# Ten more weight buffers in the last expert phase, and the output scaling moved ahead of the low-part subtraction

## The chip, the cores and the metric

The kernel runs on one core of a Trainium2 chip. The metric is the device time of one execution in microseconds, as the median of several runs. Engines are named as in the profile: PE is TensorE, with PEld for its weight loads, DVE is VectorE, ACT is ScalarE, POOL is GpSimd, and SP is SyncE, which only starts DMAs here (SPq in the rows).

## The reference, cut to what matters

```python
x = x + layernorm(attention(layernorm(x)))   # 2048 tokens x 128, 16 heads of 8, sigmoid scores, gates
x = x + layernorm(experts(layernorm(x)))
# experts(): logits = xn @ router; the two best of 8 experts by softmax weight
# for e in 8: out += comb[:, e] * (silu(clip(xn @ gate_e, -10, 10)) * (xn @ up_e)) @ down_e
# one shared expert without a weight is added, of width 128 (each of the 8 has width 512)
```

Everything is float32 at the interface. The expert products are made from float16 halves: each operand is a high part and a low part, and three matmuls (high x high, high x low, low x high) stand for one.

## The kernel before

The 2048 tokens are taken in four blocks of 512. Attention runs over block i while the experts of block i-1 are worked in between its rounds. After attention of the last block (i = 3) there is nothing left to hide behind: the experts of the fourth block (`NB` = 4, called "late" in the code) run alone. That is the tail.

For each block the router sorts tokens by expert into 15 tiles (`NT`) of 128 rows. The rows go to memory by an indirect DMA (`scatter`), come back as tiles (`load_tiles`), and each tile is then one *unit*; unit 0 is the shared expert over all 512 tokens, and unit u (1 to 15) works on tile u-1. A unit's steps are:

- PE `gate` into one bank, DVE clips it (`hidden` part 0, L1274), ACT takes the sigmoid (`silu`, L636)
- PE `up`, DVE multiplies clipped gate and up (`hidden` part 2, L1281), POOL multiplies that by the sigmoid (L584)
- in the tail ACT casts the product to float16, the high part (`hidden_high`, L652); DVE subtracts the high part and so makes the low part (`hidden_low`, L1293)
- PE `hidden_out` multiplies by the down weights; DVE scales the result (`outputs`, L1312; L1307 for unit 0), and SP saves it (`save_y`, L480)

In the tail the order on PE in iteration u is gate(u), down product of unit u-3 (`LAG` = 3), turning of the next tile (L854), up(u). The order on DVE in iteration u is clip(u), low part of unit u-2, output of unit u-3, product(u). PE waits in `late_out` only for the low part of its own unit and for the bank. After the 16 units come the drain (`drain`: three outputs and two low parts), the gather of the rows (L569), their weighted sum, a layer norm, and the store.

The weights of a tile's expert are fetched by SP per tile: 512 KB of gate and up weights into a ring of three buffers (`gu_ring`, L459) and 256 KB of down weights into a ring of five (`dn_ring`, L464). SP waits for the `up` of three tiles before to reuse a gate/up buffer and for the down product of five tiles before to reuse a down buffer. In its program the loads of tiles 0 and 1 stand ahead of the tile loads (L473) and a store (L484), those of tiles 2 to 14 behind them; from tile 6 on each load of tile t is followed by the save of the output of tile t-6, for which SP waits until DVE has scaled it.

The buffers `kT` (keys), `vg` (gated values) and `res` (sigmoids) serve attention alone and stand unused in the tail.

Of the kernel before, what the change touches and what calls it, by code (L numbers as in the profile page):

```python
# [23 lines left out]
D = 128  # L24
# [7 lines left out]
NB = T // TB  # L32
ST = T // P
E = 8
F = 512
FC = F // P
NQKV = 3 * D + H
NT = 15
NU = NT + 1
WE = 2 * F + FC * D  # L40
GS, DS = 3, 5
ROUNDS = NG * ST
LAG = 3
# [7 lines left out]
F16 = mybir.dt.float16  # L51
# [59 lines left out]
def build(nc, x, wqkv, vecs, consts, ident16, wo, router, gu, down, out):  # L111
    ctx = ExitStack()
    with ctx:  # L113
        def sb(name, shape, dt=F32):
            return ctx.enter_context(nc.sbuf_tensor(name, shape, dt))

        def sem(name):
            return ctx.enter_context(nc.semaphore(name))
# [9 lines left out]
        vg = sb("vg", [P, ST, H, HD])  # L128
# [14 lines left out]
        gu_ring = sb("gu_ring", [P, GS, 4 * F], F16)  # L143
        dn_ring = sb("dn_ring", [P, DS, 2 * FC * D], F16)
# [56 lines left out]
        kT = sb("kT", [P, NG, T], F16)  # L201
        res = sb("res", [P, 2, G, TB])

        NQK = 2 * SUB * H
        with ExitStack() as pro_ctx:
            def scratch(name, shape, dt=F32):
                return pro_ctx.enter_context(nc.sbuf_tensor(name, shape, dt))
# [4 lines left out]
            lnb_all = scratch("lnb_all", [P, P])  # L212
            ssq = scratch("ssq", [P, NQK])
            rn = scratch("rn", [P, NQK])
            rn_t = scratch("rn_t", [P, NQK])
            gk_prod = scratch("gk_prod", [P, H, HD])
# [14 lines left out]
        gu_dram = nc.dram_tensor("gu_dram", (E, P, 4 * F), F16).ap()  # L231
        dn_dram = nc.dram_tensor("dn_dram", (E, P, 2 * FC * D), F16).ap()
# [41 lines left out]
        tile_turned = sem("tile_turned")  # L274
        gu_loaded = [sem(f"gu_loaded{n}") for n in range(GS)]
        dn_loaded = [sem(f"dn_loaded{n}") for n in range(DS)]
        y_ready = sem("y_ready")
        y_saved = sem("y_saved")
        y_gathered = sem("y_gathered")
# [20 lines left out]
        av_mm = sem("av_mm")  # L300
# [10 lines left out]
        gate_mm = sem("gate_mm")  # L311
        up_mm = sem("up_mm")
# [10 lines left out]
        def late(i):  # L323

            return i == NB

        def gate_bank(i, u):
            return S[:, 0, :] if late(i) and u % 2 else GB[:]

        def up_bank(i, u):  # L330
            return (S[:, 1, :] if u % 2 else UB) if late(i) else GB[:]

        def shared_bank(i):
            return UB if late(i) else GB[:]

        def y_bank(i, u):

            return ((OB if u % 2 else AV[:]) if late(i) else GB[:])[:, 0:D]

        def tile_bank(i, t):  # L340
            return S[:, 2 + t % 2, :].bitcast(F16)[:, 0:2 * P] if late(i) else GB[:].bitcast(F16)[:, (2 + t % 2) * 2 * P:(3 + t % 2) * 2 * P]

        def turned_with(u):

            return (0, 1) if u == 0 else tuple(range(u + 1, min(u + 2, NT)))
# [9 lines left out]
        def scale(n):  # L355
            return scl[:, n:n + 1]
# [49 lines left out]
        def wait(eng, s, value):  # L406

            if not isinstance(value, int) or value > 0:
                eng.wait_ge(s, value)
# [5 lines left out]
        def _(sp):  # L415
# [35 lines left out]
            def load_weights(i, t):  # L451

                m = (i - 1) * NT + t
                e = sp.value_load(tile_e[0:1, t:t + 1], min_val=0, max_val=E - 1)
                if m >= GS:

                    n = m - GS
                    sp.wait_ge(up_mm, n // NT * NU + n % NT + 2)
                sp.dma_start(gu_ring[:, m % GS, :], gu_dram[bass.ds(e, 1)].rearrange("o p n -> p (o n)")).then_inc(gu_loaded[m % GS], 16)  # L459
                if m >= DS:  # L460

                    n = m - DS
                    sp.wait_ge(down_mm, n // NT * NU + n % NT + 2)
                sp.dma_start(dn_ring[:, m % DS, :], dn_dram[bass.ds(e, 1)].rearrange("o p n -> p (o n)")).then_inc(dn_loaded[m % DS], 16)  # L464

            def load_tiles(i, n):

# [237 lines left out]
        def _(pe):  # L705
# [84 lines left out]
            def free(readers):  # L790

                for s, value in readers:
                    wait(pe, s, value)
# [63 lines left out]
            def three_passes(bank, w_hi, w_lo, v_hi, v_lo, first=True, last=True):  # L857
                for n, (w, v) in enumerate(((w_hi, v_hi), (w_hi, v_lo), (w_lo, v_hi))):
                    mm = nc.tensor.matmul(bank, w, v, start=first and n == 0, stop=last and n == 2)  # L859
                return mm  # L860

            def expand(bank, u, m, w):

                if u == 0:
                    g = gu_shared[:].rearrange("p (h w n) -> p h w n", h=2, w=2)
                    return three_passes(bank, g[:, 0, w, :], g[:, 1, w, :], xn_hi[:], xn_lo[:])
                g = gu_ring[:, m % GS, :].rearrange("p (h w n) -> p h w n", h=2, w=2)
                v = xT[:, (u - 1) % 3, :]
                for c in range(FC):
                    f = slice(c * P, (c + 1) * P)  # L870
                    mm = three_passes(bank[:, f], g[:, 0, w, f], g[:, 1, w, f], v[:, 0:P], v[:, P:2 * P])
                return mm

            def gate(i, u, readers):

                n, m = (i - 1) * NU + u, (i - 1) * NT + u - 1
                free(readers)
                if u == 0:
                    pe.wait_ge(xn_ready, i * 3)
                    pe.wait_ge(weights_split, E + 1)  # L880
                else:
                    pe.wait_ge(tile_turned, m + 1)
                    pe.wait_ge(gu_loaded[m % GS], (m // GS + 1) * 16)
                expand(gate_bank(i, u), u, m, 0).then_inc(gate_mm, 1)
                return [(gate_clipped, n + 1)]

            def up(i, u, readers):

                n, m = (i - 1) * NU + u, (i - 1) * NT + u - 1
                free(readers)  # L890
                expand(up_bank(i, u), u, m, 1).then_inc(up_mm, 1)
                return [(prod_ready, n + 1)]

            def shared_out(i, readers):
# [11 lines left out]
            def hidden_out(i, u, readers):  # L906

                n, m = (i - 1) * NU + u, (i - 1) * NT + u - 1
                free(readers)
                pe.wait_ge(hid_split, n + 1)  # L910
                pe.wait_ge(dn_loaded[m % DS], (m // DS + 1) * 16)
                w = dn_ring[:, m % DS, :].rearrange("p (h c d) -> p h c d", h=2, c=FC)
                for c in range(FC):
                    t = slice(c * P, (c + 1) * P)
                    mm = three_passes(y_bank(i, u), hid_hi[:, u % LAG, t], hid_lo[:, u % LAG, t], w[:, 0, c, :], w[:, 1, c, :],
                                      c == 0, c == FC - 1)
                mm.then_inc(down_mm, 1)
                return [(y_ready, n + 1)]
# [93 lines left out]
            for u in range(NU):  # L1012
                n = (NB - 1) * NU + u
# [15 lines left out]
        def _(dve):  # L1029
# [265 lines left out]
            def tile_copied(i, t):  # L1295

                dve.wait_ge(tile_mm, (i - 1) * NT + max(t + 1, 2))
                if t >= 3:

                    dve.wait_ge(up_mm, (i - 1) * NU + t - 1)  # L1300
                v.tensor_copy(xT[:, t % 3, :], tile_bank(i, t)).then_inc(tile_turned, 1)  # L1301

            def outputs(i, u):

                dve.wait_ge(down_mm, (i - 1) * NU + u + 1)
                if u == 0:
                    v.tensor_scalar(acc, shared_bank(i).rearrange("p (s d) -> p s d", s=SUB), scale(S_OUT), None, ALU.mult).then_inc(y_ready, 1)  # L1307
                    return
                if u == 1:

                    wait(dve, y_saved, (i - 1) * NT * 16)
                v.tensor_scalar(y_out[:, u - 1, :], y_bank(i, u), scale(S_OUT), None, ALU.mult).then_inc(y_ready, 1)  # L1312
# [9 lines left out]
            def unit_part(i, u, part):  # L1322
                if part == 0:
                    hidden(i, u, 0)
                elif part == 1:

                    if not late(i):
                        for t in turned_with(u):
                            tile_copied(i, t)
                        if u > LAG:  # L1330
                            outputs(i, u - LAG)
                    if u >= 2:
                        hidden_low(i, u - 2)
                    if u == LAG or u > LAG and late(i):
                        outputs(i, u - LAG)
                else:
                    hidden(i, u, 2)
# [96 lines left out]
            def rounds(i, experts):  # L1434
                for k in range(ROUNDS):
                    if experts:
# [15 lines left out]
                        for u in range(NU):  # L1452
                            for part in (0, 1, 2):
                                if unit_round(u, part) == k:
                                    unit_part(i, u, part)
# [90 lines left out]
```

## Time and profile before

| | before |
|---|---|
| median of 3 runs | 738.81 us (736.51 to 739.65) |
| profiled execution, own time | 737.3 us |
| its span | 734.6 us |
| PE busy | 617.4 us (84%) |
| ACT busy | 566.3 us (77%) |
| DVE busy | 418.1 us (57%) |
| POOL busy | 160.2 us (22%) |

The span runs from the first to the last instruction; 2.7 us of the execution's own time lie outside it. Shares are averages over stages with different limits: attention, up to about 626 us, is a stage of its own, and the change is in the stage behind it.

### The profile page before, as it was taken

What the parts mean: (1) busy time and instruction counts of PE and PEld (TensorE: products, weight loads), DVE (VectorE), ACT (ScalarE), POOL (GpSimd) and SP (SyncE); (2) the same over time, 40 slices, a digit from 0 to 9 for tenths busy, and PEclk for the clock granted to TensorE, in tenths of its full rate; (3) what the DMA queues carried; (4) which work ended last, traced back from release to release, by engine and by line L of the source; (5) the groups of instructions that cost most, each with busy time, mean ns of one, the idle gap of its engine ahead of it and who ended that gap; (6) DMA issues with size and microseconds to landing.
All of it is one profiled execution on the core that took longest, in us unless ns stands there. A gap on an engine that the chain in (4) does not pass through costs nothing. (4 is left out here: it accounts for less than half of the span.)

```text
span 734.6 us, 15277 instructions
## 1 busy us (share of the span) xinstructions
PE 617.4 (84%) x5928; PEld 255.2 (35%) x5928; DVE 418.1 (57%) x1107; ACT 566.3 (77%) x661; POOL 160.2 (22%) x149
## 2 busy tenths in 40 slices
PE   3587999999999999999999999999999999217840
PEld 2452211112223444442234444422344444107730
DVE  6875185910654555526765555367655553687953
ACT  1579899998999888889998888899988888004520
POOL 1122000000041222240412222314122223143442
PEclk9999999999999999999999999999999999758985
DMA  8600001610035444210364442103634421039921
GB/s 323 226 29 30 29 9 53 267 65 9 1 116 190 127 140 141 81 55 12 119 201 125 144 141 80 45 21 115 195 111 153 140 73 44 15 115 303 296 91 36
DMA packets 47639, 82.02 MB, mean 112 GB/s; under 512 B 5456, under 2 KB 25168, under 8 KB 47568
## 3 DMA queue, kind: packets, MB, share of 16 engines
q1 hardware_dynamic: 45088, 76.31, 32.1%
q0 software_dynamic: 2048, 4.20, 1.9%
q8 instruction: 47, 0.77, 0.4%
q10 hardware_dynamic: 432, 0.54, 0.3%
q14 instruction: 24, 0.20, 0.1%
HBM read 64.59 MB, written 16.45 MB: 110 GB/s over the span
## 5 line engine op out<-in xcount | busy, mean ns | idle before, releaser
L662 ACT ACTIVATE res<-S 128x1024 f32<-128x1024 f32 x348 | 349.3, 1068 | 27.5 <-PE S L772 14.1
L786 PE MATMUL AV<-res,vg 128*8 128x512 f32 x2048 | 310.4, 596 | 2.4 <-DVE coll L1160 2.4
L662 ACT ACTIVATE res<-UO 128x1024 f32<-128x1024 f32 x164 | 175.3, 1069 | 11.6 <-PE S L772 11.0
L584 POOL TENSOR_TENSOR work<-work 128x512 f32<-128x512 f32 x64 | 81.6, 1275 | 262.6 <-DVE work L1281 262.5
L772 PE MATMUL S<-qT,kT 32*128 32x512 f16 x696 | 103.4, 386 | 2.3 <-ACT res L662 2.0
L859 PE MATMUL GB<-xT,gu_ring 128*128 128x128 f16 x1164 | 81.8, 220 | 12.3 <-DVE work L1281 4.7
L636 ACT ACTIVATE work<-work,scl 128x512 f32<-128x512 f32 x64 | 46.6, 728 | 50.7 <-DVE work L1274 50.7
L859 PEld LDWEIGHTS GB<-xT,gu_ring 128*128 128x128 f16 x1164 | 65.5, 98 | 46.1 <-DVE work L1281 15.0
L556 POOL DMA_INDIRECT xs_dram<-xrow,slot x32 | 31.2, 974 | 211.2 <-DVE slot L1261 202.7
L1274 DVE TENSOR_SCALAR work<-GB,scl 128x512 f32<-128x512 f32 x56 | 45.3, 809 | 55.5 <-PE GB L859 55.5
L772 PEld LDWEIGHTS S<-qT,kT 32*128 32x128 f16 x696 | 25.7, 91 | 132.8 <-ACT res L662 79.0
L786 PEld LDWEIGHTS AV<-res,vg 128*8 128x8 f32 x2048 | 37.9, 87 | 79.4 <-ACT res L662 34.7
L772 PE MATMUL UO<-qT,kT 32*128 32x512 f16 x328 | 63.6, 384 | 0.0
L1293 DVE TENSOR_TENSOR hid_lo<-work,hid_hi 128x512 f16<-128x512 f32 x64 | 52.1, 814 | 3.2 <-ACT hid_hi L652 1.6
L1281 DVE SCALAR_TENSOR_TENSOR work<-work,scl,GB 128x512 f32<-128x512 f32 x48 | 35.8, 747 | 23.5 <-PE GB L859 22.6
L859 PE MATMUL GB<-dn_ring,hid_hi 128*128 128x128 f16 x360 | 35.4, 220 | 6.4 <-DVE work L1274 3.5
L1432 DVE TENSOR_SCALAR gate_q<-GB 128x512 f32<-128x512 f32 x16 | 11.1, 692 | 52.1 <-PE GB L802 52.1
L1301 DVE COPY xT<-GB 128x256 f16<-128x256 f16 x45 | 12.8, 291 | 45.7 <-PE GB L854 45.7
L569 POOL DMA_INDIRECT y_tok<-ys_dram,slot x32 | 30.5, 953 | 33.8 <-DMA ys_dram<-work 25.3
L772 PEld LDWEIGHTS UO<-qT,kT 32*128 32x128 f16 x328 | 15.4, 90 | 61.0 <-ACT res L662 38.0
L859 PEld LDWEIGHTS GB<-dn_ring,hid_hi 128*128 128x128 f16 x360 | 25.9, 98 | 21.2 <-DVE work L1274 10.4
L859 PE MATMUL GB<-dn_ring,hid_lo 128*128 128x128 f16 x180 | 32.5, 219 | 0.0
(230 smaller groups left out, 635.7 us busy)
## 6 DMA issues: line engine op xcount, KB each, us to landing
gu_ring<-gu_dram SPq DMA_DIRECT2D x60, 512.0 KB, 3.8
dn_ring<-dn_dram SPq DMA_DIRECT2D x60, 256.0 KB, 3.3
work<-in_gu SPq DMA_DIRECT2D x8, 512.0 KB, 10.7
gu_dram<-gu_ring SPq DMA_DIRECT2D x8, 512.0 KB, 2.6
ys_dram<-work SPq DMA_DIRECT2D x60, 64.0 KB, 2.6
work<-in_down SPq DMA_DIRECT2D x8, 256.0 KB, 11.2
dn_dram<-dn_ring SPq DMA_DIRECT2D x8, 256.0 KB, 2.9
work<-xs_dram SPq DMA_DIRECT2D x4, 448.0 KB, 4.8
```

Of the source, the lines that this page charges most:

```text
L556: nc.gpsimd.indirect_dma_start(xs_dram, bass.IndirectOffsetOnAxis(ap=slot[:, i % 2, n * SUB + j:n * SUB + j + 1], axis=0), xrow[:, j, :], ...
L569: nc.gpsimd.indirect_dma_start(y_tok[:, n, j, :], None, ys_dram, bass.IndirectOffsetOnAxis(ap=slot[:, i % 2, n * SUB + j:n * SUB + j + 1], ...
L584: nc.gpsimd.tensor_tensor(hid[u % 2], prod[u % 2], sg[u % 2], ALU.mult).then_inc(hid_ready, 1)
L636: nc.scalar.activation(sg[c % 2], gate_c[c % 2], ACT.Sigmoid, scale=scale(S_SIG)).then_inc(sg_ready, 1)
L662: nc.scalar.activation(res[:, k % 2, 2 * half:2 * half + 2, :].rearrange("p h t -> p (h t)"), score_banks(i, k, half).rearrange("p h t -> ...
L772: mm = nc.tensor.matmul(banks[:, j % 2, :], kT[r, g, s * P:(s + 1) * P], qT[r, g, :], start=True, stop=True)
L786: mm = nc.tensor.matmul(AV[32 * j:32 * j + HD, :], vg[:, s, G * g + j, :], res[:, k % 2, j, :], start=s == 0, stop=s == ST - 1)
L859: mm = nc.tensor.matmul(bank, w, v, start=first and n == 0, stop=last and n == 2)
L1274: v.tensor_scalar(gate_c[u % 2], gate_bank(i, u), scale(S_HI), scale(S_LO), ALU.min, ALU.max).then_inc(gate_clipped, 1)
L1281: v.scalar_tensor_tensor(out=prod[u % 2], in0=gate_c[u % 2], scalar=scale(S_PROD), in1=up_bank(i, u), op0=ALU.mult, op1=ALU.mult).then_inc ...
L1293: v.tensor_tensor(hid_lo[:, u % LAG], hid[u % 2], hid_hi[:, u % LAG], ALU.subtract).then_inc(hid_split, 1)
L1301: v.tensor_copy(xT[:, t % 3, :], tile_bank(i, t)).then_inc(tile_turned, 1)
```

## The change

In the tail, tiles 3 to 8 get their gate/up weights in six places of their own, four in `kT` and two in the second half of `res`, and tiles 5 to 8 get their down weights in four places in `vg`. Each has its own semaphore. SP waits once, at tile 3, until the last attention product is done. Tiles behind these return to the rings, with the tile number shifted by six and four; the ring waits then look at tiles 0 to 2 (done long before) and for gate/up of tiles 12 to 14 at tiles 9 to 11. The number of DMAs, their sizes and their order on SP stay as they were.

On DVE the tail's iteration u becomes clip(u), output of unit u-3, low part of unit u-2, product(u). The drain is as it was, and so are the blocks before the last.

```diff
+        kT_rows, res_rows, vg_rows = kT[:].rearrange("p g t -> p (g t)"), res[:].rearrange("p n g t -> p (n g t)").bitcast(F16), vg[:].rearrange("p s h d -> p (s h d)").bitcast(F16)
+        gu_more = [kT_rows[:, n * 4 * F:(n + 1) * 4 * F] for n in range(4)] + [res_rows[:, n * 4 * F:(n + 1) * 4 * F] for n in (2, 3)]
+        dn_more = [vg_rows[:, n * 2 * FC * D:(n + 1) * 2 * FC * D] for n in range(4)]
...
+        def gu_place(i, t):
+
+            m, n = (i - 1) * NT + t, t - GS
+            if late(i) and n >= 0:
+                if n < len(gu_more):
+                    return gu_more[n], gu_extra[n], 16
+                m = (i - 1) * NT + t - len(gu_more)
+            return gu_ring[:, m % GS, :], gu_loaded[m % GS], (m // GS + 1) * 16
...
+                if late(i) and t == GS:
+
+                    sp.wait_ge(av_mm, NB * ROUNDS)
+                more_gu, more_dn = (len(gu_more), len(dn_more)) if late(i) else (0, 0)
+                to, loaded, _ = gu_place(i, t)
+                if m >= GS and not (more_gu and GS <= t < GS + more_gu):
+
+                    n = m - GS - (more_gu if GS <= t - more_gu < 2 * GS else 0)
                     sp.wait_ge(up_mm, n // NT * NU + n % NT + 2)
...
-                    pe.wait_ge(gu_loaded[m % GS], (m // GS + 1) * 16)
-                expand(gate_bank(i, u), u, m, 0).then_inc(gate_mm, 1)
+                    pe.wait_ge(*gu_place(i, u - 1)[1:])
+                expand(gate_bank(i, u), u, i, 0).then_inc(gate_mm, 1)
...
+                    if late(i) and u >= LAG:
+                        outputs(i, u - LAG)
                     if u >= 2:
                         hidden_low(i, u - 2)
-                    if u == LAG or u > LAG and late(i):
+                    if u == LAG and not late(i):
                         outputs(i, u - LAG)
```

`dn_place` is `gu_place` for the down weights, with `DS`, `dn_more`, `dn_extra`, `dn_ring` and `dn_loaded`.

## Rows read from the trace of the kernel before

**Rows 1.** Busy time per stretch of the tail; the columns are named in the head.

```profile
core 0: us, PE busy (x) PEld busy (x) DVE busy (x) ACT busy (x) POOL busy (x), PEclk, DMA share, GB/s
670.00:680.00 10.00, 8.66 (x150) 8.17 (x146) 10.00 (x14) 5.32 (x11) 4.77 (x4) 1.00 0.88 289
...
690.00:700.00 10.00, 8.13 (x135) 7.42 (x132) 10.00 (x15) 5.63 (x12) 4.86 (x4) 1.00 0.94 293
```

**Rows 2.** The chain that ended last, one of its repeats: start, us, what.

```profile
687.77 0.94 issue
688.71 0.34 DVE work L1312
689.05 0.66 DVE work L1281
689.71 0.73 DVE work L1274
690.44 0.04 DVEq L1280
690.47 0.10 DVE hid_lo L1293
```

**Rows 3.** Timeline of DVE, POOL and PE around unit 10: start, us, instruction.

```profile
687.54 1.25 DVE L1293 TENSOR_TENSOR hid_lo<-work,hid_hi 128x512 f16<-128x512 f32 x1
688.89 0.27 PE L859 MATMUL UO<-dn_ring,hid_hi 128*128 128x128 f16 x2
688.97 0.73 DVE L1281 SCALAR_TENSOR_TENSOR work<-work,scl,S 128x512 f32<-128x512 f32 x1
689.63 0.80 DVE L1274 TENSOR_SCALAR work<-GB,scl 128x512 f32<-128x512 f32 x1
689.67 0.83 PE L859 MATMUL UO<-xT,gu_ring 128*128 128x128 f16 x12
689.78 1.27 POOL L584 TENSOR_TENSOR work<-work 128x512 f32<-128x512 f32 x1 [1.54 <-DVE work L1281]
690.35 1.25 DVE L1293 TENSOR_TENSOR hid_lo<-work,hid_hi 128x512 f16<-128x512 f32 x1
691.52 0.34 DVE L1312 TENSOR_SCALAR work<-UO,scl 128x128 f32<-128x128 f32 x1
691.78 0.73 DVE L1281 SCALAR_TENSOR_TENSOR work<-work,scl,UO 128x512 f32<-128x512 f32 x1
```

**Rows 4.** L1293 over the whole kernel: duration in ns, least, median and most.

```profile
L1293 DVE TENSOR_TENSOR hid_lo<-work,hid_hi x64: 677/693/1260, 232.3 to 709.0; 128x512 f16<-128x512 f32 x64
```

**Rows 5.** Timeline of the drain, DVE and POOL.

```profile
706.50 0.68 DVE L1293 TENSOR_TENSOR hid_lo<-work,hid_hi 128x512 f16<-128x512 f32 x1
706.66 1.65 POOL L584 TENSOR_TENSOR work<-work 128x512 f32<-128x512 f32 x1 [1.54 <-DVE work L1281]
707.10 0.34 DVE L1312 TENSOR_SCALAR work<-UO,scl 128x128 f32<-128x128 f32 x1
710.71 0.35 DVE L1312 TENSOR_SCALAR work<-UO,scl 128x128 f32<-128x128 f32 x1 [0.76 <-PE UO L859]
```

**Rows 6.** Timeline around unit 3, where the shared expert's output is scaled.

```profile
669.53 0.80 DVE L1274 TENSOR_SCALAR work<-S,scl 128x512 f32<-128x512 f32 x1
670.29 0.22 PE L859 MATMUL UO<-dn_shared,hid_lo 128*128 128x128 f16 x1
671.43 0.74 DVE L1307 TENSOR_SCALAR work<-UO,scl 128x512 f32<-128x512 f32 x1
```

**Rows 7.** Timeline of the SP queue and of a gate product that waited for weights.

```profile
663.13 0.36 SPq L459 DMA_DIRECT2D gu_ring<-gu_dram  x1
688.63 0.34 SPq L459 DMA_DIRECT2D gu_ring<-gu_dram  x1
694.42 0.83 PE L859 MATMUL GB<-xT,gu_ring 128*128 128x128 f16 x12 [1.10 <-DMA gu_ring<-gu_dram]
```

**Rows 8.** DMA traffic from 660 to 712 us: queue, packets, MB, share.

```profile
q1 hardware_dynamic: 7902, 12.40, 72.5%
```

**Rows 9.** Issue to landing of the tail's gate/up loads: least, median, most.

```profile
DMA to landing us min/median/max: 3.5/4.7/5.6
```

More of the change, by code:

```diff
@@ L276, in build @@
         dn_loaded = [sem(f"dn_loaded{n}") for n in range(DS)]
+        gu_extra = [sem(f"gu_extra{n}") for n in range(len(gu_more))]
+        dn_extra = [sem(f"dn_extra{n}") for n in range(len(dn_more))]
         y_ready = sem("y_ready")
@@ L341, in tile_bank, with dn_place @@
             return S[:, 2 + t % 2, :].bitcast(F16)[:, 0:2 * P] if late(i) else GB[:].bitcast(F16)[:, (2 + t % 2) * 2 * P:(3 + t % 2) * 2 * P]
+        def gu_place(i, t):
[5 more added lines that the diff above has]
+            return gu_ring[:, m % GS, :], gu_loaded[m % GS], (m // GS + 1) * 16
+        def dn_place(i, t):
+            m, n = (i - 1) * NT + t, t - DS
+            if late(i) and n >= 0:
+                if n < len(dn_more):
+                    return dn_more[n], dn_extra[n], 16
+                m = (i - 1) * NT + t - len(dn_more)
+            return dn_ring[:, m % DS, :], dn_loaded[m % DS], (m // DS + 1) * 16
         def turned_with(u):
@@ L454, in load_weights @@
                 e = sp.value_load(tile_e[0:1, t:t + 1], min_val=0, max_val=E - 1)
-                if m >= GS:
-                    n = m - GS
+                if late(i) and t == GS:
[4 more added lines that the diff above has]
+                    n = m - GS - (more_gu if GS <= t - more_gu < 2 * GS else 0)
                     sp.wait_ge(up_mm, n // NT * NU + n % NT + 2)
-                sp.dma_start(gu_ring[:, m % GS, :], gu_dram[bass.ds(e, 1)].rearrange("o p n -> p (o n)")).then_inc(gu_loaded[m % GS], 16)
-                if m >= DS:
-                    n = m - DS
+                sp.dma_start(to, gu_dram[bass.ds(e, 1)].rearrange("o p n -> p (o n)")).then_inc(loaded, 16)
+                to, loaded, _ = dn_place(i, t)
+                if m >= DS and not (more_dn and DS <= t < DS + more_dn):
+                    n = m - DS - (more_dn if DS <= t - more_dn < 2 * DS else 0)
                     sp.wait_ge(down_mm, n // NT * NU + n % NT + 2)
-                sp.dma_start(dn_ring[:, m % DS, :], dn_dram[bass.ds(e, 1)].rearrange("o p n -> p (o n)")).then_inc(dn_loaded[m % DS], 16)
+                sp.dma_start(to, dn_dram[bass.ds(e, 1)].rearrange("o p n -> p (o n)")).then_inc(loaded, 16)
             def load_tiles(i, n):
@@ L860, in three_passes, with expand @@
                 return mm
-            def expand(bank, u, m, w):
+            def expand(bank, u, i, w):
                 if u == 0:
@@ L866, in expand @@
                     return three_passes(bank, g[:, 0, w, :], g[:, 1, w, :], xn_hi[:], xn_lo[:])
-                g = gu_ring[:, m % GS, :].rearrange("p (h w n) -> p h w n", h=2, w=2)
+                g = gu_place(i, u - 1)[0].rearrange("p (h w n) -> p h w n", h=2, w=2)
                 v = xT[:, (u - 1) % 3, :]
@@ L890, in up @@
                 free(readers)
-                expand(up_bank(i, u), u, m, 1).then_inc(up_mm, 1)
+                expand(up_bank(i, u), u, i, 1).then_inc(up_mm, 1)
                 return [(prod_ready, n + 1)]
@@ L910, in hidden_out @@
                 pe.wait_ge(hid_split, n + 1)
-                pe.wait_ge(dn_loaded[m % DS], (m // DS + 1) * 16)
-                w = dn_ring[:, m % DS, :].rearrange("p (h c d) -> p h c d", h=2, c=FC)
+                pe.wait_ge(*dn_place(i, u - 1)[1:])
+                w = dn_place(i, u - 1)[0].rearrange("p (h c d) -> p h c d", h=2, c=FC)
                 for c in range(FC):
```

## The prediction

> **What bounds the kernel now.** Both edits touch only the experts of the last block, so the view to open first is the busy time by stretches over the tail. The reader is to see that from 670 to 700 us DVE is busy 10.00 of every 10 us, PE 8.1 to 8.7, POOL under 5, ACT under 6, and that the DMA engines are at 0.88 to 0.94 with 289 to 293 GB/s; PE's granted clock is 1.00, the level of 2.4 GHz [rows 1]. So two things are near their limit there, DVE and DMA. The chain of waits, read next, says which one sets the end: it repeats one pattern per unit, clip, a touch of the low part, 0.94 us of "issue", output scaling, product, with no DMA and no PE in it [rows 2]. The timeline then shows what the 0.94 us is. The low part (L1293) starts at 690.35 and lasts 1.25 us, where over the kernel its median is 0.693 [rows 3, 4]. It ends at 691.60. POOL's multiply (L584) started at 689.78 and ended at 691.05, 0.55 us earlier [rows 3]. In the unit before, the low part had the same 1.25. In the drain the low part got in 0.16 us ahead of POOL; it then took 0.68, and POOL 1.65 instead of 1.27 [rows 5]. So the two exclude each other: a low part that arrives while POOL works is held until POOL is done and needs 0.55 us more. DVE's "busy" 10.00 contains about 0.56 us per unit of standing.
>
> The cycle that sets the tail is therefore: product starts at 688.97, ends 689.70; POOL starts 0.08 later, works 1.27; low part ends 0.55 after POOL; output scaling starts 0.08 before that end; next product 0.26 later, at 691.78. That is 0.73 + 0.08 + 1.27 + 0.55 - 0.08 + 0.26 = 2.81 us, the distance 691.78 - 688.97 [rows 3].
>
> **The order on DVE.** Moved: 12 output scalings of 128x128 (units 1 to 12, in iterations 4 to 15) and the one of 128x512 (unit 0, iteration 3). Nothing is added or removed. In the new order the scaling starts where the low part starts now, at 0.73 us after the clip, and the low part 0.26 us later. Against the row of unit 10: POOL has then still 691.05 - 690.61 = 0.44 us to go, so the low part still ends 0.55 after POOL, and the product follows at once. The cycle loses the 0.26 and nothing else: 2.55 us. POOL's 1.27 stays in it; what is late next is POOL again, for DVE's own four steps need only 0.66 + 0.73 + 0.26 + about 0.61 = 2.26 us.
>
> Does the scaling itself run beside POOL? The drain has it: at 707.10 it took 0.34 us in the middle of POOL's 1.65, as long as it takes elsewhere; the clip, the same kind of instruction, overlaps POOL in each unit at 0.80 [rows 3, 5]. I take 0.34 and no delay. The Trainium skill (SBUF — State Buffer, "Who interferes with whom") names `tensor_scalar` among the DVE instructions that can take the port pair shared with GpSimd; the scaling is one. If it did so here the move would bring nothing; the row at 707.10 speaks against it, and I keep it as a rival.
>
> Iteration 3: the scaling of unit 0 could start at 669.53 + 0.73 = 670.26, but its last matmul ends at 670.51 [rows 6]. It would start near 670.6, run 0.74, overlap 0.08 with the low part, and that one (0.69) ends at 671.95; the product follows at 671.87. Now the scaling starts at 671.43 and the product 0.66 later, 672.09. Gain 0.22.
>
> Sum: 12 x 0.26 + 0.22 = 3.3 us. From product(15) on (two low parts, three outputs, to the last scaling at 710.71 [rows 5]), then gather, sum and store, the order is unchanged and moves as a block.
>
> **What the move adds as a wait.** Output u-3 waits for PE's down product of u-3, and behind it on DVE stand the low part and the product, on which POOL, ACT and PE wait. Now that product starts 0.10 after the low part's end (688.89 against 688.79), and needs 0.83: done near 689.72, while DVE takes it at 691.52, 1.8 us of slack [rows 3]. In the new order the scaling comes 1.3 us after the low part's end (0.66 + 0.73 - 0.08), the result 0.93 after it: slack 0.38. PE's own round (down product and turning 0.78, two products of 12 matmuls at 0.67 each, as 0.83 less the overlap) is 2.12 of 2.55, 0.43 more. A gate product may thus come 0.8 us late before DVE feels it. Today one comes 1.10 us late for want of weights [rows 7] and costs nothing; in the new order it would cost 0.3.
>
> **The ten places.** They change when SP may issue. Tiles 2, 3, 4... no longer wait for `up` of three tiles before, so from 663.13 [rows 7] on tiles 2 to 6 go out at SP's own pace. From tile 7 on SP is held by the save that stands before each load (output of tile t-7, scaled in iteration t-3), so the load leads its gate by almost four units instead of two: about 7.7 us against a landing of 3.5 to 5.6 [rows 9]. Tiles 12 to 14 again wait for `up` of three tiles before: lead 2 x 2.55 = 5.1, plus the 0.8 tolerance makes 5.9, just over the longest landing. On the path this edit costs or brings 0 by itself today, since DVE hides the late weights; it is cover for the first edit. The wait on the last attention product was met at 626 us and costs nothing; SP's issue work, under 2.1 us per tile, fits in 2.55.
>
> Can DMA carry it? The stretch moves 12.40 MB [rows 8]; the last tile's gate/up weights have about 11.6 MB ahead of or in them (less the last down weights and the last saves). The nearest row for a rate is 293 GB/s at a share of 0.94, thus 312 at full share [rows 1]. From 660.5: 37.2 us, 697.7, with about 1 us to land 698.7. Gate(15) needs them about 3.3 us before today's 702.7, thus 699.4, or 700.2 with the tolerance. It holds at 312. At 293 it lands at 701.1, about 1 to 1.5 late: that is the upper bound of this part within the forecast; the lower is 0.
>
> **Forecast.** Own time 737.3 - 3.3 = 734.0, span 731.3. The profiled execution lies 1.5 below the median of the runs shown, so for a median 738.81 - 3.3 = 735.5.
>
> **Rivals.**
> *Weights late at the end.* DMA does no better than the 293 of its best stretch; the last tiles cost 1.4 us and 1.9 remain: 736.9. For: 0.94 share, and gates that wait. Against: part of that share was waiting on SP's holds.
> *The scaling is held by POOL like the low part.* Then it ends after 691.05, the low part after it, and the product is again near 691.8: no gain, 738.8. Against: 707.10.
> *The cycle loses POOL too.* If DVE fell to its bare 2.26 us, 12 x 0.55 = 6.6 and 0.2: 732.0. Nothing frees POOL's 0.08 + 1.27 from standing between product and low part; against.
> *Slower: the weights become the bound.* All loads crowd behind one another, the gate waits for them, the down product waits behind the gate, and the scaling now holds DVE for it. At 250 GB/s the last weights land at 660.5 + 46.4 + 1 = 707.9, 7.9 us after 700.0, less 3.3: 743.4. It decides (over 0.5% slower) below some 257 GB/s. Against: the stretches already ran at 289 to 293.
>
> **How the numbers follow.** Forecast 0.64, late weights 0.17, scaling held 0.06, POOL gone 0.05, weights the bound 0.08. A measurement can tell about 0.5% (3.7 us) from no change; 3.3 lies just under it. With a scatter of about 1 us between medians, 0.45 of the forecast's chance falls beyond 3.7: 0.29, with the 0.05 that makes 0.34 faster. Slower is the last rival, 0.08; within 0.5% the rest, 0.58. The range: below, 3.3 plus two such scatters gives 733.2; above, it takes in late weights and most of no gain, 738.6.
>
> **What the profile will show.** Right, if the order on DVE is L1274, L1312, L1293, L1281, a unit takes 2.55 us, L1293 lasts about 0.98 (0.55 + 0.44) instead of 1.25, L1312 0.34, POOL still 1.27, and the last L1312 starts near 707.4. The places are right if SP issues the loads of tiles 2 to 6 by about 670 and gates of tiles 3 to 11 have no wait on DMA. Wrong, if DVE shows idle time before L1312 that PE ends, if L1312 lasts over 0.5, or if DMA waits of over 0.8 us stand before late gates.

## The result

| | before | after |
|---|---|---|
| median | 737.71 us (10 runs, 736.51 to 739.65) | 735.08 us (10 runs, 733.32 to 735.63) |
| ratio | | 0.9957, 95% interval 0.9946 to 0.9968 |
| profiled execution, own time | 737.3 us | 735.2 us |
| its span | 734.6 us | 733.4 us |

The ratio is formed from all the runs, and amounts to 3.2 us of 737.7; the two medians differ by 2.6 us. The forecast was a gain of 3.3 us, and a median of 735.5 us.

The busy time by stretches of the kernel after, with the columns of [rows 1]:

```profile
660.00:670.00 10.00, 5.08 (x47) 4.83 (x48) 3.28 (x6) 2.89 (x6) 2.87 (x3) 0.50 0.71 203
670.00:680.00 10.00, 9.22 (x150) 8.43 (x149) 9.87 (x16) 6.04 (x12) 4.43 (x4) 0.98 1.04 389
680.00:690.00 10.00, 8.89 (x151) 8.31 (x149) 10.00 (x16) 6.04 (x12) 5.08 (x4) 1.00 0.99 331
690.00:700.00 10.00, 8.75 (x149) 8.18 (x147) 10.00 (x17) 5.94 (x12) 5.08 (x4) 1.00 0.86 274
```

DVE is still "busy" throughout and PE has more to do per stretch (8.8 to 9.2 in the three at full clock, against 8.1 to 8.7 in [rows 1]). The loads have moved forward: 389 GB/s in the first stretch at full clock, 274 in the last, where it was 289 and 293.

The timeline around unit 10 answers to [rows 3] (L1304 is the clip, L1342 the scaling, L1323 the low part, L1311 the product, L614 POOL's multiply):

```profile
689.43 0.73 DVE L1311 SCALAR_TENSOR_TENSOR work<-work,scl,S 128x512 f32<-128x512 f32 x1
689.61 0.27 PE L889 MATMUL UO<-vg,hid_hi 128*128 128x128 f16 x2 [0.28 <-issue]
690.09 0.80 DVE L1304 TENSOR_SCALAR work<-GB,scl 128x512 f32<-128x512 f32 x1
690.25 1.27 POOL L614 TENSOR_TENSOR work<-work 128x512 f32<-128x512 f32 x1 [1.29 <-DVE work L1311]
690.81 0.34 DVE L1342 TENSOR_SCALAR work<-UO,scl 128x128 f32<-128x128 f32 x1
691.07 1.00 DVE L1323 TENSOR_TENSOR hid_lo<-work,hid_hi 128x512 f16<-128x512 f32 x1
691.99 0.73 DVE L1311 SCALAR_TENSOR_TENSOR work<-work,scl,UO 128x512 f32<-128x512 f32 x1
```

From product to product it is 691.99 - 689.43 = 2.56 us, where [rows 3] has 2.81. The scaling runs in the middle of POOL's 1.27 us and takes its 0.34. The low part lasts 1.00 instead of 1.25, and ends at 692.07, 0.55 after POOL's end at 691.52, as before.

The span fell by 1.2 us only. Two rows show why: POOL's first scatter, whose place in the program is ahead of everything that the change touches, and the last scaling.

```profile
651.11 0.99 POOL L586 DMA_INDIRECT xs_dram<-xrow,slot  x1 [21.65 <-DVE slot L1291]
...
709.59 0.35 DVE L1342 TENSOR_SCALAR work<-UO,scl 128x128 f32<-128x128 f32 x1 [0.71 <-PE UO L889]
```

In the trace of before the first scatter stands at 649.12 and the last scaling at 710.71 [rows 5]. The tail between the two fell from 61.59 to 58.48 us, by 3.11; the work ahead of it ended 1.99 us later. In the other traces below that scatter stands anywhere from 647.90 to 650.95, with the same work ahead of it. The delay is as old as the first block: its first scatter stands at 207.79 before and at 209.74 after, 1.95 later. It goes with PE's granted clock from 40 to 80 us in all twelve traces, without an exception in the order: 0.87 has the last block's scatter at 650.87 to 651.11 (this trace, e2 and e5), 0.89 at 650.31 (e3), 0.93 at 649.94 (e4), 0.94 at 648.90 to 649.12 (before and e8), 0.95 and 0.96 at 648.51 or earlier. So comparisons below use the tail from first scatter to last scaling, besides the times.

### The profile page after: what moved, and what is told of

The parts are those of the page before. It is cut to its first block, busy times and chain, and to the rows that moved or that the text cites. A ratio compares the mean times of both kernels' runs of the same rounds, so it can differ in the third digit from the quotient of the medians.

```text
span 733.4 us, 15277 instructions
## 1 busy us (share of the span) xinstructions
PE 620.0 (85%) x5928; PEld 255.7 (35%) x5928; DVE 414.1 (56%) x1107; ACT 566.4 (77%) x661; POOL 160.2 (22%) x149
## 4 chain that ended last, share of the span: by engine, by line
PE 72%; DVE 15%; issue 5%; ACT 3%; POOL 2%; DMA 2%; POOLq 0%; DVEq 0%
PE AV L816 37%; PE GB L889 16%; PE S L802 6%; PE UO L802 3%; DVE work L1304 2%; DVE work L1311 2%; PE GB L842 2%; DVE work L1443 2%; ACT res L692 1%; DVE coll L1190 1%; DVE gate_q L1464 1%; PE UO L782 1%; PE GB L884 1%; DVE work L1342 1%; POOL y_tok L599 1%
## 5 line engine op out<-in xcount | busy, mean ns | idle before, releaser
L614 POOL TENSOR_TENSOR work<-work 128x512 f32<-128x512 f32 x64 | 81.7, 1276 | 259.5 <-DVE work L1311 259.4
L889 PE MATMUL GB<-xT,gu_ring 128*128 128x128 f16 x1128 | 79.9, 221 | 11.2 <-DVE work L1311 4.7
L889 PEld LDWEIGHTS GB<-xT,gu_ring 128*128 128x128 f16 x1128 | 64.0, 98 | 44.9 <-DVE work L1311 15.0
L1304 DVE TENSOR_SCALAR work<-GB,scl 128x512 f32<-128x512 f32 x56 | 45.3, 809 | 56.0 <-PE GB L889 56.0
L1323 DVE TENSOR_TENSOR hid_lo<-work,hid_hi 128x512 f16<-128x512 f32 x64 | 47.9, 749 | 3.2 <-ACT hid_hi L682 1.6
L1311 DVE SCALAR_TENSOR_TENSOR work<-work,scl,GB 128x512 f32<-128x512 f32 x48 | 35.8, 746 | 23.5 <-PE GB L889 22.7
```

What stands on the lines that cost most here:

```text
L614: nc.gpsimd.tensor_tensor(hid[u % 2], prod[u % 2], sg[u % 2], ALU.mult).then_inc(hid_ready, 1)
L1304: v.tensor_scalar(gate_c[u % 2], gate_bank(i, u), scale(S_HI), scale(S_LO), ALU.min, ALU.max).then_inc(gate_clipped, 1)
L1311: v.scalar_tensor_tensor(out=prod[u % 2], in0=gate_c[u % 2], scalar=scale(S_PROD), in1=up_bank(i, u), op0=ALU.mult, op1=ALU.mult).then_inc ...
L1323: v.tensor_tensor(hid_lo[:, u % LAG], hid[u % 2], hid_hi[:, u % LAG], ALU.subtract).then_inc(hid_split, 1)
```

## Experiments

The kernel before had medians of 738.41 us beside e1 to e4, 737.41 beside e5 to e7, and 737.73 beside e8 to e10. Each ratio is formed from all the runs of both kernels, so it need not be the quotient of the two medians. The tail and the cycle are of one traced execution each.

| run | median us | ratio (95%) | tail us | cycle of a unit us |
|---|---|---|---|---|
| e1 order only | 736.24 | 0.9975 (0.9960 to 0.9989) | 63.15 | 2.56, with gaps |
| e2 places only | 737.96 | 0.9993 (0.9981 to 1.0004) | 61.84 | 2.82 |
| e3 the change again | 734.25 | 0.9941 (0.9925 to 0.9957) | 58.36 | 2.56 |
| e4 low part behind the product | 732.44 | 0.9927 (0.9911 to 0.9943) | 55.80 | 2.24 |
| e5 half multiply, new order | 732.05 | 0.9911 (0.9882 to 0.9940) | 55.90 | 2.24, with gaps |
| e6 half multiply, old order | 731.19 | 0.9915 (0.9891 to 0.9939) | 55.62 | 2.28, with gaps |
| e7 e4, other bank and drain | 730.18 | 0.9898 (0.9878 to 0.9917) | 55.80 | 2.24 |
| e8 e4, other bank | 730.41 | 0.9900 (0.9885 to 0.9915) | 56.06 | 2.24 |
| e9 e7 again | 730.23 | 0.9900 (0.9885 to 0.9915) | 55.51 | 2.24 |
| e10 e4 again | 731.76 | 0.9927 (0.9913 to 0.9941) | 56.44 | 2.24 |

### The two halves of the change

e1 is the kernel before with the new order alone:

```diff
+                    if late(i) and u >= LAG:
+                        outputs(i, u - LAG)
                     if u >= 2:
                         hidden_low(i, u - 2)
-                    if u == LAG or u > LAG and late(i):
+                    if u == LAG and not late(i):
                         outputs(i, u - LAG)
```

> Only the order on DVE is new (clip, output scaling, low part, product); the weights keep their rings of three and five. Theory (the order is the whole gain, the places only its cover): a unit's cycle falls from 2.81 towards 2.55 us, but gates now come late for want of weights by more than DVE's tolerance in some units, since the lead of a gate/up load shrinks to two cycles, 5.1 us, against landings of 3.5 to 5.6. Expected 1.5 to 3.0 us below the kernel before, with waits on DMA before several gates and some idle time of DVE before L1312 or L1281. Rival A (the places matter not at all): the full 3.2 us, cycle 2.56 throughout. Rival B (the places were the gain): within 0.5 us of the kernel before.

e2 is the changed kernel with that edit undone, so the places alone.

> The ten places without the new order on DVE. Theory: DVE hides late weights already, so the time stays within 0.5 us of the kernel before and the cycle stays 2.81 us, though nearly no gate waits for weights any more. Rival B (the places were the gain): about 3 us faster.

e3 is the changed kernel as it is.

> The changed kernel once more, on the same chip as the two halves: 3.2 us below the kernel before by every theory, unit cycle 2.56 us. If its first 100 us are as long as in the trace of before, the last scaling starts near 707.6 instead of 709.59, and the 2.0 us by which attention ended later in the first trace were that run's clock, not the change's.

By the ratios e1 gained 0.25%, 1.85 us, e2 0.07% with an interval that holds 1, e3 0.59%, 4.4 us (by the medians 2.2, 0.5 and 4.2 us). So the places by themselves bring nothing that can be told from zero, and the order without them brings nearly half. The whole is not the sum of the two: the cover is worth about 2 us (2.0 by the medians of e1 and e3, 2.5 by the ratios), but only to a kernel that has the order. This is what the theory said of both. e3's own tail of 58.36 repeats the 58.48, with its first scatter at 650.31, 1.2 late against 649.12. It doesn't settle by itself whether the change makes the work ahead of the tail later; e6 to e10 do, for they hold the same places and have that scatter as early as 647.90.

What the order does without the places is in e1's timeline, DVE and PE around unit 12 (L1274 clip, L1312 scaling, L1293 low part, L1281 product):

```profile
692.65 0.73 DVE L1281 SCALAR_TENSOR_TENSOR work<-work,scl,S 128x512 f32<-128x512 f32 x1
694.75 1.19 PE L859 MATMUL GB<-xT,gu_ring 128*128 128x128 f16 x12 [2.86 <-DMA gu_ring<-gu_dram]
695.98 0.81 DVE L1274 TENSOR_SCALAR work<-GB,scl 128x512 f32<-128x512 f32 x1 [2.59 <-PE GB L859]
697.26 0.35 DVE L1312 TENSOR_SCALAR work<-UO,scl 128x128 f32<-128x128 f32 x1 [0.47 <-PE UO L859]
```

A gate waits 2.86 us for weights, the clip behind it 2.59, and the hoisted scaling 0.47 more. From the product at 692.65 to the next one it is 6.05 us, 3.49 more than a cycle: more than the wait. PE stood idle before the gate, and its granted clock, 1.00 until then, is 0.50 to 0.53 for the three us from 695 on, the level of 1.2 GHz. The gate took 1.19 us instead of 0.83, and the down product and `up` behind it were slow as well.

```profile
696.00:697.00 1.00, 1.00 (x12) 1.00 (x10) 0.79 (x1) 0.17 (x1) 0.00 (x0) 0.50 0.59 239
697.23 1.43 PE L859 MATMUL UO<-xT,gu_ring 128*128 128x128 f16 x12
```

In the same trace five gates wait for weights, 6.5 us together, and landings go up to 6.3 us (before has five such waits too, 3.2 us together, which DVE's 2.81 hide):

```profile
PE GB L859 <- DMA gu_ring<-gu_dram: 4.0, 3, 2.9
PE S L859 <- DMA gu_ring<-gu_dram: 2.5, 2, 1.3
DVE work L1274 <- PE GB L859: 2.8, 2, 2.6
DVE work L1274 <- PE S L859: 1.7, 2, 1.3
```

```profile
DMA to landing us min/median/max: 3.6/5.0/6.3
```

(Columns of the first: who waited for what, us in total, times, longest; the second is the landing of its gate/up loads.) In that execution the late weights, with the clock that fell behind one of them, ate the whole gain: its tail of 63.15 is longer than before's 61.59, with its own time at 737.03. Over 12 executions e1 lies between 733.99 and 739.72, a spread of 5.7 us; the full change spreads by 3.3 (six runs of e3) and 2.3 (the ten runs above), the kernel before by 3.4 (23 runs). So the order alone makes the time less steady, and the places take that away; that late weights are the reason is argued from the one trace of e1. In the trace of the full change one gate waits, 0.4 us:

```profile
PE GB L889 <- DMA gu_ring<-gu_dram: 0.4, 1, 0.4
```

e2's cycle is that of [rows 3]: the product at 685.46, the low part of the next iteration at 686.84 with 1.25 us, the next product at 688.27.

```profile
685.46 0.73 DVE L1311 SCALAR_TENSOR_TENSOR work<-work,scl,S 128x512 f32<-128x512 f32 x1
686.84 1.25 DVE L1323 TENSOR_TENSOR hid_lo<-work,hid_hi 128x512 f16<-128x512 f32 x1
688.27 0.73 DVE L1311 SCALAR_TENSOR_TENSOR work<-work,scl,UO 128x512 f32<-128x512 f32 x1
```

### Is it POOL that holds the low part?

e5 and e6 cut POOL's multiply in the tail to 256 of 512 columns, so half of that product is left out; e5 has the new order, e6 the old one (with the places in both).

```diff
-                    nc.gpsimd.tensor_tensor(hid[u % 2], prod[u % 2], sg[u % 2], ALU.mult)
+                    cols = slice(0, TB // 2) if i == NB else slice(0, TB)
+                    nc.gpsimd.tensor_tensor(hid[u % 2][:, cols], prod[u % 2][:, cols], sg[u % 2][:, cols], ALU.mult)
```

> The changed kernel, with POOL's multiply in the tail cut to 256 of 512 columns: half of that product is left out, so that POOL is through in about 0.65 us. Theory (POOL's multiply holds the low part): POOL ends before or just as the low part arrives, L1323 lasts 0.69, the cycle is DVE's bare sum, 2.24 us (the cycle that the run with the low part behind the product had), 13 x 0.32 = 4 us below the changed kernel, less what late weights cost. Rival (something else makes the low part slow): cycle 2.56 as before, no gain.

> The same half multiply on POOL (half of that product left out), with the ten places but the old order on DVE (clip, low part, scaling, product). Theory: without the hold the order is worth nothing, so the time is that of the half multiply with the new order within 0.7 us, cycle 2.24 to 2.3 us; POOL, at 0.08 + 0.65 behind the product, ends about when the low part arrives (0.73 behind the clip), which may leave up to 0.05 us a unit. Rival (the gain of the order lies in something other than POOL's time, such as an earlier bank or save): the two still differ by about 3 us.

With POOL at 0.73 us the order is worth nothing: 0.9911 and 0.9915. e6 has the very order of the kernel before, and this is its unit, DVE and POOL:

```profile
687.43 0.80 DVE L1305 TENSOR_SCALAR work<-S,scl 128x512 f32<-128x512 f32 x1
687.59 0.73 POOL L615 TENSOR_TENSOR work<-work 128x256 f32<-128x256 f32 x1 [1.64 <-DVE work L1312]
688.16 0.71 DVE L1324 TENSOR_TENSOR hid_lo<-work,hid_hi 128x512 f16<-128x512 f32 x1
688.27 0.72 ACT L667 ACTIVATE work<-work,scl 128x512 f32<-128x512 f32 x1 [0.73 <-DVE work L1305]
688.79 0.34 DVE L1343 TENSOR_SCALAR work<-AV,scl 128x128 f32<-128x128 f32 x1
...
689.71 0.80 DVE L1305 TENSOR_SCALAR work<-GB,scl 128x512 f32<-128x512 f32 x1
```

The low part lasts 0.71, not 1.25, with nothing changed on DVE; only POOL was shorter. It ended at 688.32, 0.16 into the low part, and the low part ended 0.55 after it once more, at 688.87; that cost it about 0.03. ACT is no rival: its sigmoid starts 0.11 after the low part here, where the low part takes 0.71, and 0.11 after it in the kernel before, where it takes 1.25 (690.35 in [rows 3]):

```profile
690.46 0.72 ACT L636 ACTIVATE work<-work,scl 128x512 f32<-128x512 f32 x1 [1.30 <-DVE work L1274]
```

The cycle is 689.71 - 687.43 = 2.28. The time of the low part hangs on POOL's multiply and on nothing else that differs here. What these two kernels wait for instead is weights: e5's gates wait 2.2 us for them in its trace, so its 2.24 does not show in full in the time.

### Turning the contention round

If the two exclude each other and the first one wins, the low part should stand directly behind the product, ahead of POOL's multiply, which then runs beside the next clip and scaling. PE does up ahead of the down product, so that the product doesn't wait for the way over the low part.

```diff
 # DVE, tail: clip(u), output(u - 4), product(u), low part(u - 2)
+                elif part == 1 and late(i):
+                    if u > LAG:
+                        outputs(i, u - LAG - 1)
...
                     hidden(i, u, 2)
+                    if late(i) and u >= 2:
+                        hidden_low(i, u - 2)
 # PE, tail: gate, turn, up, down product
-                if u >= LAG:
-                    late_out(NB, u - LAG)
                 if u > 0:
                     turn_tiles(NB, u, [])
...
+                if u >= LAG:
+                    late_out(NB, u - LAG)
```

> From the changed kernel: in the tail DVE's low part stands behind the product (clip, output scaling of unit u-4, product, low part of u-2), PE's down product behind up, the save of an output one tile later. Theory (low part and POOL's multiply exclude each other, and the cycle product, POOL, low part sets 2.55): the low part gets in ahead of POOL's multiply, lasts 0.68 each time, and POOL's 1.27 lies beside the next clip and scaling; DVE's bare sum of 2.26 us sets the cycle, 13 x 0.29 = 3.8 less 0.3 in the drain: 3 to 3.5 us below the changed kernel, if PE (2.12 per unit) and the loads (851 KB in 2.26 us, 376 GB/s, against 389 in the best stretch so far) keep up; if these bind, 1 to 2.5 us. Rival (the low part is slow for another reason, such as ACT's high part or its float16 output): it stays at 1.0 to 1.25 us and the time does not fall, or rises by the longer way to the down product.

```profile
688.86 0.74 DVE L1312 SCALAR_TENSOR_TENSOR work<-work,scl,UO 128x512 f32<-128x512 f32 x1
689.52 0.68 DVE L1324 TENSOR_TENSOR hid_lo<-work,hid_hi 128x512 f16<-128x512 f32 x1
690.12 0.80 DVE L1305 TENSOR_SCALAR work<-S,scl 128x512 f32<-128x512 f32 x1
690.84 0.34 DVE L1343 TENSOR_SCALAR work<-UO,scl 128x128 f32<-128x128 f32 x1
691.10 0.74 DVE L1312 SCALAR_TENSOR_TENSOR work<-work,scl,S 128x512 f32<-128x512 f32 x1
```

In e4's timeline the low part takes 0.68 and the cycle is 2.24 us, DVE's bare sum. POOL's multiply stands beside the clip. It is a semaphore that puts it there: the multiply overwrites the buffer that the low part reads, waits for it, and starts 0.17 us after the low part's end:

```profile
690.37 1.28 POOL L615 TENSOR_TENSOR work<-work 128x512 f32<-128x512 f32 x1 [0.96 <-DVE hid_lo L1324]
```

So in e4's units the two never overlap. What happens when they do, and the low part isn't behind, only the drains show. In [rows 5] the low part is 0.16 ahead and takes 0.68, POOL 1.65. In e4's drain POOL's row starts 0.01 us ahead, and again the low part is through in 0.68 while POOL takes 1.82:

```profile
701.56 1.82 POOL L615 TENSOR_TENSOR work<-work 128x512 f32<-128x512 f32 x1 [0.96 <-DVE hid_lo L1324]
701.57 0.68 DVE L1324 TENSOR_TENSOR hid_lo<-work,hid_hi 128x512 f16<-128x512 f32 x1
```

The tail fell by 2.7 us to 55.80; against e3 on the same chip the medians differ by 1.8 (734.25 to 732.44), less than the 3 to 3.5 expected, and the tails by 2.56. That was a miss in size. About 1 us of it is at unit 4, where DVE stands 1.01 us before the product:

```profile
673.60 0.74 DVE L1338 TENSOR_SCALAR work<-UO,scl 128x512 f32<-128x512 f32 x1
675.35 0.75 DVE L1312 SCALAR_TENSOR_TENSOR work<-work,scl,UO 128x512 f32<-128x512 f32 x1 [1.01 <-PE UO L890]
```

With that 1 us off as well the tails would be some 3.6 us apart, what was expected.

`up` of unit 4 writes the bank UB, in which the shared expert's output still waits to be scaled. e7 puts that output into AV, and moves both low parts of the drain behind the output of unit 13.

```diff
-            return UB if late(i) else GB[:]
+            return AV[:] if late(i) else GB[:]
...
-                    shared_out(i, [(prod_ready, n + LAG)])
+                    shared_out(i, [(coll_ready, NB * NG)])
...
-                up(NB, u, ([(prod_ready, n - 1)] if u > 0 else []) + ([(y_ready, (NB - 1) * NU + 1)] if u == LAG + 1 else []))
+                up(NB, u, ([(prod_ready, n - 1)] if u > 0 else []))
...
-                    hidden_out(i, u, [(y_ready, n - 1)] if u >= 3 else [])
+                    hidden_out(i, u, [(y_ready, n - 1)] if u >= 2 else [])
...
-                if late(i) and n < 2:
-                    hidden_low(i, NU - 2 + n)
+                if late(i) and n == 1:
+                    hidden_low(i, NU - 2)
+                    hidden_low(i, NU - 1)
```

> From the kernel with the low part behind the product: the shared expert's output goes to the bank AV, so that up of unit 4 no longer waits for its scaling; and in the drain both low parts stand behind the output of unit 13, so that POOL's last multiply isn't held. Expected: DVE's 1.01 us of idle before the product of unit 4 goes, and about 0.5 us in the drain (POOL's last multiply 1.27 instead of 1.81): 1.5 us below e4, cycle still 2.24. If the drain's new order holds the last low part up, only 1.0.

e8 keeps the bank AV and has e4's drain again; e9 and e10 are e7 and e4 on the same chip.

> e7 without its new order in the drain: only the shared expert's output in AV is left of it over e4. In e7's trace the drain gained nothing (5.81 us from the last product to the last scaling, 5.69 in e4). Theory: e8 equals e7 within 0.3 us, is about 1.0 us below a kernel with the low part behind the product and the old bank, and DVE has no idle time before the product of unit 4. Rival: e7's drain was worth 0.5 us and its trace was an unlucky one; then e8 is 0.5 us above e7.

> e7 again, on the same chip as e8 and e10, to compare: within 0.3 us of e8 by the theory, 0.5 us below it by the rival.

> e4 again, on the same chip: 1.0 us above e8 (the idle time before the product of unit 4).

The three side by side: 730.41 (e8), 730.23 (e9), 731.76 (e10). The bank is worth 1.35 us by the medians, and e8's product of unit 4 follows its scaling at once:

```profile
672.89 0.74 DVE L1338 TENSOR_SCALAR work<-AV,scl 128x512 f32<-128x512 f32 x1
673.55 0.73 DVE L1312 SCALAR_TENSOR_TENSOR work<-work,scl,UO 128x512 f32<-128x512 f32 x1
```

From the product of unit 3 to that of unit 4 it is 2.65 us, against 3.74 in e4, 1.1 less. The tails don't show it (56.06 in e8, 55.80 in e4): e8's trace is of the slowest of its four runs, with 3.4 us of waits for weights in it, and e4's trace has none.

The drain's new order is worth 0.2 at most: POOL's last multiply did fall from e4's 1.82 to 1.27 us, but from the last product to the last scaling it took 5.81 us (698.50 to 704.31) in e7 and 5.69 (699.27 to 704.96) in e8. The time was won and lost again. The down product of unit 15 started 4.29 us after the last product in e7 and 4.82 in e8, so 0.53 earlier. But from its start to the last scaling e7 took 1.52 us and e8 0.87, for its matmuls were slower:

```profile
702.79 0.42 PE L890 MATMUL UO<-dn_ring,hid_hi 128*128 128x128 f16 x2
703.00:704.00 1.00, 1.00 (x12) 1.00 (x10) 0.35 (x1) 0.00 (x0) 0.00 (x0) 0.50 0.00 0
```

```profile
704.09 0.27 PE L890 MATMUL UO<-dn_ring,hid_hi 128*128 128x128 f16 x2 [1.68 <-issue]
704.00:705.00 1.00, 0.83 (x12) 0.69 (x12) 0.29 (x2) 0.00 (x0) 0.00 (x0) 1.00 0.00 0
```

The first two rows are e7's, the other two e8's. PE's granted clock was 0.50 in that us of e7, the level of 1.2 GHz, and 1.00 in e8. e9, the same kernel as e7, has 0.50 there too; e4 and e10, with the old drain, have 1.00. PE had stood 1.15 us in e7 before the down product of unit 14, and 1.68 in e8 before that of unit 15; why the clock fell in the one and not in the other stays open. The best version, e7 or e8, lies 1.0% below the kernel before.

## Why the prediction was right

- *The number.* 735.5 was said and 735.08 measured, and part of that is luck: the 3.3 us were taken off 738.81, the median of three runs, where ten runs have 737.71. Taken off that, the forecast is 734.4, 0.7 too low. The gain itself is 2.6 us by the medians, 3.2 by the ratio, 3.11 by the tail. For the profiled execution 734.0 was said and 735.2 came, because the work ahead of the tail took 1.99 us longer.
- *The cycle.* 2.55 was said, 2.56 measured, 12 times over. The 0.26 came off as a whole, because the scaling lies beside POOL [rows 3] and the low part still ends 0.55 after POOL.
- *The hold.* That the 1.25 us of the low part were POOL's was argued from one length and one row of the drain [rows 4, 5]; e6 shows it, by taking POOL's time away with DVE's program as it was before. e4 agrees: with no multiply beside it the low part takes 0.68. The rule of the Trainium skill (SBUF — State Buffer, "Who interferes with whom"), "Issue order, not op shape, decides who blocks", agrees with the rows in which the two overlap: 0.68 us for the low part in front of POOL and 1.65 for POOL [rows 5], 1.00 to 1.25 for the low part behind it. The rows of e4's drain that start 0.01 us apart, POOL's first, are too close to tell.
- *The rival that the scaling is held too* fell: L1342 took 0.33 to 0.35 us throughout the tail, inside POOL's 1.27 in the units.
- *Unit 3.* 0.22 was said. From product(2) to product(3) it was 3.22 us before and 2.95 after, so 0.27 came off. In the sum it can't be seen, for product(2) came 20.01 us after the first scatter, 0.26 later than before (19.75), so that product(3) stands at 22.97 before and 22.96 after. PE was at 0.50 of its clock, the level of 1.2 GHz, for all of 660 to 670 in this trace. e2, with the old order, had the same slow start: product(2) at 20.01 and product(3) at 23.24, 0.28 later than with the new one. So the term was right, and the tail's 3.11 is 12 x 0.26 + 0.27, less 0.26 that the slower start cost.
- *Slack of the hoisted wait.* 0.38 was said. The down product started at 689.61, needs 0.83, so 690.44; DVE took it at 690.81: 0.37.
- *Tolerance for a late gate.* 0.8 was said. A gate in its place ends at 689.33 and the clip starts at 690.09: 0.76. But the price of late weights was set too low: from one wait of 1.10 us 0.3 a time was made. e1's waits went up to 2.86, the longer ones stopped the clip as well, and behind the longest PE's clock fell, so that it cost 3.49 us. The prediction named neither. So the places were judged rightly as cover, at 0 by themselves (e2: 0.5 us, not to be told from 0), and undervalued in what they cover, about 2 us.
- *The rate of the loads.* 312 GB/s was taken as the most; from 670 to 680 us 389 flowed. The trace of before already has 371 from 664 to 672 us. The rivals of late weights (0.17) and of weights as the bound (0.08) rested on the low figure and got too much. The Trainium skill (DMA: Bandwidth & Descriptors, "Specifications") gives about 358 GB/s as the limit of HBM for one core; the trace shows 389 over 10 us, with this one core at work, and the measurement decides.
- *The marks.* The last scaling was to start near 707.4; less the 1.99 from ahead of the tail it started at 707.60. Of the gates only that of tile 13 waited for weights, 0.4 us, and none of tiles 3 to 11 did. SP issued the last of tiles 2 to 6 at 672.53, 670.5 less the same 1.99, against "about 670".

## What to carry to other kernels

Read the time of one instruction against the same instruction elsewhere in the trace: an engine that is "busy" 10.00 of 10 us may stand still for a fifth of it, and the length that is too long tells that it is held. Who holds it is shown by what ends a fixed time before it (here POOL, 0.55 us) and by taking that work away (e6). Work that doesn't compete goes into such a hold for nothing, which is the change; but to turn the order round, so that the short instruction goes first and the long one runs beside what doesn't compete, is worth more (e4: 2.24 us a unit, against 2.56 for the change and 2.81 before). A wait that is hoisted costs nothing only with its cover: test the pair and each half, since neither half shows the worth of the two.

## What the hardware did that was not expected

- The loads into `kT`, issued in a burst, took 6.0 to 8.1 us to land (median 6.2), where [rows 9] has 3.5 to 5.6, and no gate waited for them in this trace (in e9's one did, 0.5 us): what counts is the lead, not the landing. The row of the kernel after for the loads into `kT`:

```profile
DMA to landing us min/median/max: 6.0/6.2/8.1
```

- POOL's multiply of half the columns took 0.73 us, not half of 1.27; about 0.19 of it doesn't scale (an estimate: 2 x 0.73 - 1.27).
- The start of the tail moved by up to 3.2 us between executions of the same work, as much as the whole change. It goes with PE's granted clock from 40 to 80 us (0.87 to 0.96), and the delay is there in full by 210 us. That the clock is the cause is argued from this order in twelve traces. A stretch with its own landmarks was needed to see the tail's 3.11 us in one trace.
- A late gate cost more than its wait: behind an idle time of 2.86 us PE's granted clock was 0.50 to 0.53 for three us (e1).
